# Retention: output rows copied apart and summed on all partitions, low scores within the rotation, variances one slot later

### What is the reference?

```python
q, k, v = query @ W_Q, ctx @ W_K, ctx @ W_V          # per head, width 32
q, k = xpos(q), xpos(k)                              # rotation of pairs, with scales
sim = (q @ k.T) * decay_mask                         # 256 x 256 per head, causal
ret = sim @ v
ret = (ret - ret.mean(-1)) / sqrt(ret.var(-1) + 1e-5)
out = (ret * silu(query @ g_w.T + g_b)) @ out_w.T + out_b
x = layernorm(x + out)
```

### What was edited?

ScalarE copies both the high and the low rows of a pair of heads out of the bank, each to its place in `ret` and in a `low` tile that now spans 128 partitions; the bank is free after these copies. VectorE then sums the two tiles in two halves, in slots 0 and 2 of the next step, in place of a sum of 32 rows for each pair. The squares follow in slots 1 and 3. In the slots with a rotation VectorE takes the low part of the slot's scores before the rotation's last addition, in place of the next slot's beginning. The variances move from slot 3 to 4 on TensorE, their decay from slot 4 to 5 on VectorE, the roots from slot 4 to 5 on GpSimd; the factor of the decay is applied to the 32 roots of a partition, and VectorE widens them to all features in slot 7. The high and low parts of the turned queries and keys move ahead in their slots.

```diff
@@ -708,7 +708,7 @@
         stack = sb("stack", [3 * S, 2, 2, C, T], F32R)
         v_pack = sb("v_pack", [P, 2, TT * HEADS * 2 * S + 2], F32R)
         v_parts = [v_pack[:, par, 0:TT * HEADS * 2 * S].rearrange("p (t h s) -> p t h s", t=TT, h=HEADS) for par in range(2)]
-        low = sb("low", [S, 2, 2 * T])
+        low = sb("low", [P, C, T])
         gate = sb("gate", [P, 2, C, T])
 
         q_rot = gate[:].rearrange("p b c t -> p b (c t)").rearrange("p b (k d) -> p b k d", k=TT)
@@ -736,12 +736,12 @@
 
         names = ("const_in c_in xa_in xr_in w_mean w_centred w_hi w_lo power ct_hi ct_lo k_projected q_projected "
                  "rot_parts rotated k_decayed qk_transposed qk_hi qk_lo v_projected v_hi v_lo x_turned x_hi x_lo gate_projected gate "
-                 "scores decayed s_hi s_lo out_pair low_rows ret rsq gated var_sums var_decayed var_eps root rstd rstd_turned normed "
+                 "scores decayed s_hi s_lo out_pair rows_copied ret rsq gated var_sums var_decayed var_eps root rstd rstd_turned normed "
                  "out_hi out_lo united biased residual ln_stats ln_mean_var ln_eps ln_rstd ln_done stored")
         s = {n: sem(n) for n in names.split()}
         (s_const, s_ct, s_xa, s_xr, s_wmean, s_wc, s_whi, s_wlo, s_power, s_cthi, s_ctlo, s_k, s_q,
          s_rp, s_rot, s_kdec, s_qkT, s_qkhi, s_qklo, s_v, s_vhi, s_vlo, s_xT, s_xhi, s_xlo, s_g, s_gate,
-         s_sc, s_dec, s_shi, s_slo, s_o, s_low, s_ret, s_rsq, s_gated, s_var, s_vd, s_ve, s_root, s_rstd, s_rT, s_norm,
+         s_sc, s_dec, s_shi, s_slo, s_o, s_rows, s_ret, s_rsq, s_gated, s_var, s_vd, s_ve, s_root, s_rstd, s_rT, s_norm,
          s_ohi, s_olo, s_u, s_biased, s_res, s_st, s_mv, s_le, s_lr, s_ln, s_store) = (s[n] for n in names.split())
         w_raw = [ret[:].rearrange("p b c t -> p (b c t)"), gate[:].rearrange("p b c t -> p (b c t)")]
         s_w = [sem(f"w{k}_in") for k in range(5)]
@@ -756,7 +756,6 @@
 
 
         OUT_SLOTS = {3: 0, 5: 1, 7: 2, 9: 3, 11: 4, 13: 5, 15: 6, 1: 7}
-        SUM_SLOTS = {4: 0, 6: 1, 8: 2, 10: 3, 12: 4, 14: 5, 0: 6, 2: 7}
 
 
         K_SLOTS, Q_SLOTS, V_SLOTS, U_SLOTS, GATE_SLOTS = (0, 2), (3, 5), (6, 9), (12, 13), (14, 15)
@@ -881,9 +880,8 @@
                 pool.tensor_tensor(veps[:], veps[:], everywhere(eps), ALU.add).then_inc(s_ve, 1)
                 pool.wait_ge(s_ve, m + 1)
                 pool.tensor_tensor(root[:], veps[:], everywhere(power), ALU.pow).then_inc(s_root, 1)
-                pool.wait_ge(s_root, m + 1)
-                pool.tensor_tensor(rstd.rearrange("p t (h s) -> p t h s", h=HEADS), root[:].unsqueeze(3).broadcast_to([P, TT, HEADS, S]),
-                                   dtab[:, 0].unsqueeze(3).broadcast_to([P, TT, HEADS, S]), ALU.mult).then_inc(s_rstd, 1)
+                pool.wait_ge(s_root, 2 * m + 1)
+                pool.tensor_tensor(root[:], root[:], dtab[:, 0], ALU.mult).then_inc(s_root, 1)
 
             def out_lo(hj, par, k):
                 pool.wait_ge(s_ohi, 2 * (2 * hj + par) + k + 1)
@@ -912,7 +910,7 @@
                         if s == 3:
                             gated(*b, 0)
                             gated(*b, 1)
-                        if s == 4:
+                        if s == 5:
                             head_rstd(*b)
                         if s == 9:
                             add_bias(*b)
@@ -965,13 +963,15 @@
                 act.wait_ge(s_dec, g + 1)
                 act.activation(sT_hi[:, k], SB[k][:, 0:3 * P], ACT.Copy).then_inc(s_shi, 1)
 
-            def low_rows(hj, par, p):
+            def rows_apart(hj, par, p):
 
                 act.wait_ge(s_o, 8 * (2 * hj + par) + p + 1)
-                act.activation(low[:, p % 2], OB[p % 2][S:2 * S, :], ACT.Copy).then_inc(s_low, 1)
+                rows, c = slice(S * (p // 2), S * (p // 2) + S), 2 * (p % 2)
+                act.activation(ret[rows, par, c:c + 2].rearrange("p c t -> p (c t)"), OB[p % 2][0:S, :], ACT.Copy)
+                act.activation(low[rows, c:c + 2].rearrange("p c t -> p (c t)"), OB[p % 2][S:2 * S, :], ACT.Copy).then_inc(s_rows, 1)
 
             def squares(hj, par, k):
-                act.wait_ge(s_ret, 8 * (2 * hj + par) + 8)
+                act.wait_ge(s_ret, 2 * (2 * hj + par) + k + 1)
                 cs = slice(2 * k, 2 * k + 2)
                 act.activation(rsq[:, cs], ret[:, par, cs], ACT.Square, scale=float(S) ** -0.5).then_inc(s_rsq, 1)
 
@@ -988,11 +988,12 @@
                             out_hi(*before(hj, par), k)
                     if here:
                         sim_hi(16 * i + s, s % 2)
+                    if proj and s in TURN_SLOTS:
+                        turned_hi(*after(hj, par), TURN_SLOTS.index(s))
                     if s in OUT_SLOTS and (prev or s > 1) and (here or s <= 1):
-                        low_rows(*((hj, par) if s > 1 else before(hj, par)), OUT_SLOTS[s])
-                    if prev and s == 2:
-                        for k in range(2):
-                            squares(*before(hj, par), k)
+                        rows_apart(*((hj, par) if s > 1 else before(hj, par)), OUT_SLOTS[s])
+                    if prev and s in (1, 3):
+                        squares(*before(hj, par), s // 2)
                     if proj:
                         n = after(hj, par)
                         if s in V_SLOTS:
@@ -1000,8 +1001,6 @@
                         if s == X_SLOT:
                             x_hi(*n, 0)
                             x_hi(*n, 1)
-                        if s in TURN_SLOTS:
-                            turned_hi(*n, TURN_SLOTS.index(s))
                         if s in GATE_SLOTS:
                             silu(*n, GATE_SLOTS.index(s))
 
@@ -1031,7 +1030,7 @@
 
         @block.vector
         def _(dve):
-            def rotate(hj, par, g, prev=False):
+            def rotate(hj, par, g, prev=False, between=None):
 
                 n = 2 * hj + par
                 t = g % 2
@@ -1056,6 +1055,8 @@
                     dve.wait_ge(s_rot, 4 * n + g)
                 dve.tensor_tensor(part[:, :, :, 0], src[:, :, :, 1], table(1, 1), ALU.mult)
                 dve.tensor_tensor(part[:, :, :, 1], src[:, :, :, 0], table(2, 1), ALU.mult).then_inc(s_rp, 1)
+                if between is not None:
+                    sim_lo(*between)
                 dve.wait_ge(s_rp, 4 * n + g + 1)
                 dve.tensor_tensor(turned, turned, rot[:], ALU.add).then_inc(s_rot, 1)
 
@@ -1085,11 +1086,16 @@
                 dve.wait_ge(s_shi, g + 1)
                 dve.tensor_tensor(sT_lo[:, k], SB[k][:, 0:3 * P], sT_hi[:, k].bitcast(F32), ALU.subtract).then_inc(s_slo, 1)
 
-            def out_sum(hj, par, p):
-                dve.wait_ge(s_low, 8 * (2 * hj + par) + p + 1)
-                rows, c = slice(S * (p // 2), S * (p // 2) + S), 2 * (p % 2)
-                dve.tensor_tensor(ret[rows, par, c:c + 2].rearrange("p c t -> p (c t)"), OB[p % 2][0:S, :], low[:, p % 2],
-                                  ALU.add).then_inc(s_ret, 1)
+            def out_sum(hj, par, k):
+
+                dve.wait_ge(s_rows, 8 * (2 * hj + par) + 7 + k)
+                cs = slice(2 * k, 2 * k + 2)
+                dve.tensor_tensor(ret[:, par, cs], ret[:, par, cs], low[:, cs], ALU.add).then_inc(s_ret, 1)
+
+            def widen_rstd(hj, par):
+                dve.wait_ge(s_root, 2 * (2 * hj + par) + 2)
+                dve.tensor_copy(rstd.rearrange("p t (h s) -> p t h s", h=HEADS),
+                                root[:].unsqueeze(3).broadcast_to([P, TT, HEADS, S])).then_inc(s_rstd, 1)
 
             def var_decay(hj, par):
                 dve.wait_ge(s_var, 2 * hj + par + 1)
@@ -1125,29 +1131,33 @@
             def step(hj, par, prev, here, proj):
                 i = 2 * hj + par
                 for s in range(HEADS):
-                    if (prev or s >= 1) and (here or s < 1):
+                    early = proj and (s - 2 in K_SLOTS or s - 2 in Q_SLOTS)
+                    if (prev or s >= 1) and (here or s < 1) and not early:
                         sim_lo(16 * i + s - 1, (s - 1) % 2)
-                    if prev and s == 4:
+                    if prev and s == 5:
                         var_decay(*before(hj, par))
+                    if proj and s - 1 in TURN_SLOTS:
+                        turned_lo(*after(hj, par), TURN_SLOTS.index(s - 1))
                     if here:
                         causal_scores(16 * i + s, s % 2)
-                    if s in SUM_SLOTS and (prev or s > 2) and (here or s <= 2):
-                        out_sum(*((hj, par) if s > 2 else before(hj, par)), SUM_SLOTS[s])
+                    if prev and s in (0, 2):
+                        out_sum(*before(hj, par), s // 2)
+                    between = (16 * i + s, s % 2) if here else None
                     if proj:
                         n = after(hj, par)
                         if s - 1 in V_SLOTS:
                             value_lo(*n, V_SLOTS.index(s - 1))
                         if s - 1 in K_SLOTS:
```

(12 more changed lines are left out.)

### What did one profiled run look like?

How to read it: one execution, slowest core, us unless ns; L and a number is a source line. 1 busy time by engine, 2 the same in 40 slices (tenths; PEclk the granted TensorE clock), 3 DMA queues, 4 the chain that set the end, 5 groups by cost and what they waited for, 6 DMA issues and landing times. The chain is left out here.

```text
span 4380.7 us, 84722 instructions
## 1 busy us (share of the span) xinstructions
PE 4015.9 (92%) x26560; PEld 3515.2 (80%) x26560; DVE 3132.5 (72%) x7202; ACT 2575.3 (59%) x7152; POOL 2197.3 (50%) x2335
## 2 busy tenths in 40 slices
PE   5999999999999987999999999999959999999998
PEld 4888888888888875888888888888848888888887
DVE  5888888888888886788778778778844444444444
ACT  4777777777777763444444444444436666666665
POOL 5556555565555632455455555545534444444443
PEclk9999999999999998999999999999969999999999
DMA  3443344333443333444454454454431111111111
GB/s 106 102 97 86 86 99 107 96 86 86 101 109 92 86 82 121 110 118 103 109 123 103 107 125 103 102 128 104 100 107 32 36 41 36 43 36 36 41 36 39
DMA packets 156248, 379.27 MB, mean 87 GB/s; under 512 B 32212, under 2 KB 36948, under 8 KB 154388
## 3 DMA queue, kind: packets, MB, share of 16 engines
q1 hardware_dynamic: 156196, 378.62, 34.2%
HBM read 126.84 MB, written 50.86 MB: 41 GB/s over the span
## 5 line engine op out<-in xcount | busy, mean ns | idle before, releaser
L1625 DVE TENSOR_TENSOR e_diff<-e_recon_bank,e_xT 128x512 f32<-128x512 f32 x512 | 333.1, 689 | 598.7 <-PE e_recon_bank L47 580.8
L966 ACT ACTIVATE r_sT_hi<-r_scores 128x384 fp32r<-128x384 f32 x512 | 251.7, 492 | 687.3 <-DVE r_scores L1077 687.3
L1577 ACT ACTIVATE e_diff<-e_diff,e_dcol 128x256 f32<-128x256 f32 x1024 | 510.5, 501 | 220.8 <-DVE e_diff L1625 220.8
L373 ACT ACTIVATE a_prob<-a_scores,a_nmax 128x256 f32<-128x256 f32 x512 | 242.4, 473 | 289.1 <-DVE a_nmax L435 289.0
L442 DVE TENSOR_SCALAR a_prob<-a_prob,a_rden 128x256 f32<-128x256 f32 (+1 forms) x1024 | 394.7, 427 | 18.1
L45 PE MATMUL a_proj<-a_w_hi,a_xt_hi 128*128 128x512 f32 x768 | 322.0, 419 | 74.9 <-DVE a_w_lo L524 33.0
L1077 DVE TENSOR_TENSOR r_scores<-r_scores,r_mtab 128x256 f32<-128x256 f32 x512 | 218.5, 427 | 236.1 <-PE r_scores L1236 235.9
L307 POOL TENSOR_TENSOR a_rstd<-a_var,a_power 128x16 f32<-128x16 f32 x128 | 373.1, 2915 | 10.0
L1540 POOL TENSOR_TENSOR e_h_hi<-e_h,e_ones 128x256 fp32r<-128x256 f32 x256 | 159.2, 622 | 419.9 <-ACT e_h L1570 419.9
L45 PE MATMUL e_recon_bank<-e_h_hi,e_dec_hi 128*128 128x256 f32 x1024 | 295.6, 289 | 33.9 <-POOL e_h_lo L1542 33.8
L45 PE MATMUL a_out<-a_pT_hi,a_v_hi 128*128 128x256 f32 (+1 forms) x1024 | 290.8, 284 | 29.8 <-DVE a_oT_lo L452 17.7
(11 more groups left out here) (219 smaller groups left out, 14587.7 us busy)
## 6 DMA issues: line engine op xcount, KB each, us to landing
a_stack<-a_qkT_hi SPq DMA_DIRECT2D x512, 128.0 KB, 2.5
r_stack<-r_qkT_hi SPq DMA_DIRECT2D x512, 128.0 KB, 2.6
r_xbuf<-x SPq DMA_DIRECT2D x65, 512.0 KB, 7.7
a_stack<-a_qkT_lo SPq DMA_DIRECT2D x256, 128.0 KB, 2.5
r_stack<-r_qkT_lo SPq DMA_DIRECT2D x256, 128.0 KB, 2.4
a_xt_raw<-xT SPq DMA_DIRECT2D x33, 512.0 KB, 6.1
r_ct_raw<-ctxT SPq DMA_DIRECT2D x33, 512.0 KB, 6.9
a_xtok<-x SPq DMA_DIRECT2D x32, 512.0 KB, 7.4
```

The source lines that it names most:

```text
L373: act.activation(prob[:, slot, 0:2 * P], SB[slot % 2][:, 0:2 * P], ACT.Exp, bias=nmax[:, slot, 1:2], accum_out=den[:, slot, 1:2])
L966: act.activation(sT_hi[:, k], SB[k][:, 0:3 * P], ACT.Copy).then_inc(s_shi, 1)
L1577: last = act.activation(diff[:, k, c * T:(c + 1) * T], diff[:, k, c * T:(c + 1) * T], ACT.Square, bias=dcol[:, at:at + 1], accum_out=sq[:, ...
L1625: dve.tensor_tensor(diff[:, k], RB[k][:], xT[:, par, 2 * k:2 * k + 2].rearrange("p c t -> p (c t)"), ALU.subtract).then_inc(s_diff, 1)
```

### How long did it take before?

| | us |
|---|---|
| median of 3 runs | 4381.09 (4378.24 to 4384.78) |
| profiled execution, its own time | 4382.45 |
| profiled execution, span | 4380.7 |
| TensorE busy | 4015.9 (92%) |
| VectorE busy | 3132.5 (72%) |
| ScalarE busy | 2575.3 (59%) |
| GpSimd busy | 2197.3 (50%) |

### What was expected?

TensorE was taken to set the pace, busy 939.26 us of 1000; regaining about 1.1 us of the 1.7 us low-score wait per batch over 32 batches gives 35 us, 4381 to 4346 us, range 4312 to 4384 us.

### Faster or slower?

The edit cost 0.82% of the run time.

The changed kernel takes 4416.18 us (4415.31 to 4416.84) against 4380.45 us before (4378.24 to 4384.78): 1.0082 times, 95% interval 1.0069 to 1.0095, slower by about 36 us. The forecast was 4346 us.

What follows compares the result with a forecast made beforehand.

Steps and rivals of the forecast that it cites:

- VectorE gives up sums of 5.4 us in a batch: Retention stage: eight sums of 32x512 at 678 ns leave VectorE per batch; net relief 2.6 us.
- What can come back is about 1.1 us in a batch: TensorE's wait for low scores: 1.7 us per batch, about 1.1 us regained, the rest partly becoming waits for ScalarE.
- The widening costs about 1.4 us: Widening of the roots, moved from GpSimd (1907 ns) to VectorE: estimated as two additions, 1.4 us.
- The two new sums, taken as 1.4 us: VectorE's two new sums over 128 partitions per batch, priced at 692 ns each, 1.4 us.
- ScalarE can hold 4.7 us of copies more: Eight more ScalarE copies per batch at 591 ns fit its idle time, though its queue lengthens in short slots.
- The way to the other side: Turning of the roots: roots and low scores about 1.5 us late per batch, nothing won, 4429 us; slower given 0.17.
- The granted clock was taken as full: TensorE in the retention stage: busy 939.26 us of 1000 at full clock; no term for a lower clock.

### Why was the prediction wrong?

The main cause of the loss is a collision of VectorE with GpSimd. The copy that widens the 32 roots to all features was moved to VectorE, into slot 7, just where GpSimd adds the output's bias to 1024 elements. Both work in SBUF. The copy, 684 ns when it runs apart, takes 2391 ns, since it ends only 0.55 us after GpSimd's addition of 2.34 us. TensorE, which turns the roots next, stands 2.8 us in every step; and in five places its clock falls to half at the end of this wait, which makes another 21 us. With nothing changed but that GpSimd's addition waits for the copy, the kernel took 4341.14 us instead of 4416.18, 0.8% less than the kernel before.

The Trainium skill states the rule: in "SBUF — State Buffer", section "SBUF: two separate sides", VectorE and GpSimd share a pair of ports as "an exclusive lock, not a bandwidth split", which a copy on VectorE in a mode that uses two ports contends for, and also a VectorE operation with two SBUF inputs, against a GpSimd operation that reads SBUF; whoever comes second waits for the whole of the other's instruction. The traces agree in four places. The stretched operation ended 0.54 to 0.56 us after GpSimd's, whatever it was: the copy, the sum of 128x512 in slot 2 (1429 instead of 680 ns), and, in the run with the variances put back, the rotation's last addition (2.44 instead of 0.68 us); with the widening back on GpSimd as well, that addition took 2.63 us. Operations with one operand in PSUM kept their times. In the kernel before, a rotation's addition met only the tail of GpSimd's widening (0.81 us instead of 0.69, ending 0.54 us behind it), and there it was the bias addition, begun while VectorE's addition still ran, that took longer: 2.82 us instead of 2.34. In one place the trace differs from the rule, and the trace decides: GpSimd's power of 5.44 us reads SBUF too, yet a rotation's addition of two SBUF inputs that lay wholly beside it took its usual 0.68 us.

Point by point:

- VectorE gives up sums of 5.4 us in a batch, and TensorE's wait for low scores shrinks: right. VectorE is busy 36.3 us in a step instead of 37.6, and this wait fell from 49.8 us in 30 batches to 20.9 us in 29.
- What can come back is about 1.1 us in a batch, out of the wait for low scores, 35 us in all: near in size once the collision is out, but partly by luck. Without the collision a step takes 45.97 us against 47.16 before, 1.2 us less. The low scores gave back 0.8 us of it (their wait fell from 49.8 to 25.0 us in 30 batches). Another 1.0 us came from a wait that the forecast left out, TensorE's for the DMA that brings the turned queries and keys (31.6 to 1.2 us), whose high and low parts the change moves ahead; that this move ended the wait was not tried by itself. And the roots, for which TensorE did not wait before, took 1.1 us away (33.8 us). These three come to 0.7 us; they do not explain the rest of the 1.2 us.
- The widening costs about 1.4 us, as two additions of 692 ns: this is the step that failed. By itself the copy costs half of that, in its place 2391 ns. The estimate took the price from the shape and did not look at what GpSimd does at that moment. The bias addition stood right behind the roots in GpSimd's queue before and after the change, so a copy that is released by the roots is bound to start beside it. The two new sums, taken as 1.4 us, cost 2.1 us for the same reason.
- ScalarE can hold 4.7 us of copies more: right. VectorE's waits for ScalarE's high part grew from 19.0 to 86.4 us, yet the kernel with the bias addition held back is faster with all these copies in it.
- The way to the other side, roots that come late at their turning because of the later variances and the widening in VectorE's queue, was named, but given as the unlikely case. It came true, with 2.8 us instead of 1.5, partly paid by waits that went away, for low scores and for the DMA of the queries and keys; but its reason was only half seen. Putting the variances back in their earlier slot left 4399.26 us: the bias addition then came earlier too and stretched the rotation's addition instead.
- The granted clock was taken as full, and no term stood for it. With 22 useless turnings that keep TensorE busy in the wait, the clock stayed full and the kernel took 4393.96 us, 22 us less, though no step at full clock became shorter. The clock fell in 10 of the 29 waits of 2.8 us; why in these and not in the others stays open.

The Trainium skill's "TensorE: Matmul & The Clock Gate", section "What's actually happening", has the clock set by how busy TensorE has been; the trace agrees in that the clock went to 0.50 at the end of the wait for the roots, and did not when useless work filled that wait.

### What carries over to other kernels?

Before a copy or a sum of two tensors within SBUF is moved to VectorE, read what GpSimd runs in that slot: beside GpSimd's additions and multiplications the price was what was left of GpSimd's instruction and 0.55 us, not the operation's own time; beside its power it was the operation's own time. When both are released by the same event, let GpSimd's work that nobody waits for go second. A wait of TensorE is priced by the clock behind it too, so compare steps at full clock and count those at a lower clock apart.

### What did the runs show of the hardware that was not expected?

- A copy that widens 128x32 to 128x1024 from SBUF to SBUF takes 684 ns on VectorE, as long as a sum of 128x512 (680 ns). The Trainium skill's "VectorE: DVE Perf Modes", section "Mode 2×_2P — use both read ports for one tensor", has such copies write two results per cycle, also in fp32, and sums of two tensors not; the trace agrees.
- The clock also fell without a long wait: with the variances in their earlier slot and the roots widened on GpSimd, TensorE stood 0.5 us for the squares, then made 16 matmuls of 16 columns in 1.93 us, and behind these the clock was 0.50. This came in 16 of 29 steps, which were 2.4 us longer than the others; part of that is the rotation's addition, 2.64 us in them and 1.75 us in the others. With only the variances put back, the clock fell behind the same wait in 7 of 29 steps. In the kernel before, with the same matmuls in the same slot and a wait of 0.1 us, it fell in none. What brings the fall was not tried by itself.
